# Expert routing in a six-stage fp32 model kernel: seven of eight sequences prepared during the last attention groups, and unread turns of the unit matrix on TensorE

### What is the reference?

```python
def _L0_ffn_ref(x, norm_w, gate_w, gate_b, w1, b1, w2, b2):
    ...
    TOP_K = 4
    B, S, H = x.shape            # 8, 128, 256
    M = B * S
    E = gate_w.shape[0]          # 16 experts
    xf = x.reshape(M, H)
    t = xf * jax.lax.rsqrt(jnp.mean(xf * xf, axis=-1, keepdims=True) + EPS) * norm_w
    logits = t @ gate_w.T + gate_b
    vals, idx = jax.lax.top_k(logits, TOP_K)
    gates_k = jax.nn.softmax(vals, axis=-1)
    G = jnp.zeros((M, E), x.dtype).at[jnp.arange(M)[:, None], idx].set(gates_k)
    h = jnp.einsum('mh,eoh->emo', t, w1) + b1[:, None, :]
    a = jnp.minimum(h[..., ::2], LIMIT)
    b = jnp.clip(h[..., 1::2], -LIMIT, LIMIT)
    act = a * jax.nn.sigmoid(ALPHA * a) * (b + 1.0)
    y = jnp.einsum('emi,edi->emd', act, w2) + b2[:, None, :]
    delta = jnp.einsum('me,emd->md', G, y)
    return x + delta.reshape(B, S, H)
...
    x = _layernorm(x + _L0_ffn_ref(x, ...), axis=-1)
```

### What was edited?

- Drain of B: unread turns of the unit matrix (`keep_warm`, into a bank of PSUM that nobody reads) go ahead of the last three groups' turns (8, 12 and 3) and ahead of the mixing of two of them (3 each).
- ScalarE squares sequences 0 to 6 two groups earlier and takes their Ln and Exp within the drain; only sequence 7 follows behind. VectorE scales sequences 0 to 2 ahead of the last layer norm and 3 to 6 right behind it, then sequence 7. The logits come in two parts (six sequences, then two), interleaved with the turns, and VectorE picks by part.
- 10 unread turns stand ahead of the turning of the sequences, 8 behind each of the four first look-ups.
- The token slots are four tiles of their own, at the same addresses; the look-ahead stays at four blocks.
- The bias products of the first half and their addition move from behind the last block to just ahead of it.
- 56 unread turns go ahead of the turning of the first half for the state space layer.

```diff
+            def keep_warm(n, to):
+                for i in range(n):
+                    tr(PS[:, to, (i % 4) * P:(i % 4 + 1) * P], ident, ident)
...
+                    if i >= total:
+                        keep_warm((8, 12, 3)[i - total], 1)
                     if 2 <= i < total + 2:
                         run("turn_p", i - 2)
                     if 3 <= i:
                         run("project", i - 3)
                     if i < total:
                         run("scores", i)
+                    if total <= i < total + 2:
+                        keep_warm(3, 1)
                     if 2 <= i < total + 2:
                         run("mix", i - 2)
...
+            keep_warm(10, 5)
+            for b in range(4):
+                turn_normed(b)
+            pe.wait_ge(sem("d_moe"), 48)
+            logits_of(0)
+            logits_of(1)
+            turn_normed(4)
+            turn_normed(5)
+            logits_of(2)
+            logits_of(3)
+            turn_normed(6)
+            logits_of(4)
+            logits_of(5)
+            turn_normed(7)
+            logits_of(6)
+            logits_of(7)
...
-            for j in range(AHEAD):
+            for j in range(FIRST):
                 rows_of(j)
+                keep_warm(8, 1)
             turn_rows(0)
             hidden(0)
...
+                if j == NBLK - 1:
+                    bias_products(0)
                 if j + 1 < NBLK:
                     turn_rows(j + 1)
                 if 0 < j < NBLK:
                     hidden(j)
                 if j > 0:
                     outputs(j - 1)
...
             pe.wait_ge(sem("C_ye"), at("C_ye", NBLK))
+            keep_warm(56, 3)
             turn_half(0)
...
-                    if g == 3 and last:
-                        squares_of(range(NB - 1))
+                    if g == 1 and last:
+                        squares_of(range(NB - 1)).then_inc(sem("C_r"), 1)
+                    if g == 2 and last:
+                        inv_rms8(slice(0, NB - 1), 1)
...
             squares_of([NB - 1]).then_inc(sem("C_r"), 1)
-            act.activation(ssq8, ssq8, ACT.Ln, scale=1.0 / D, bias=eps_ln[:, 0:1]).then_inc(sem("C_r"), 1)
-            act.wait_ge(sem("C_r"), at("C_r", 2))
-            act.activation(ssq8, ssq8, ACT.Exp, scale=-0.5).then_inc(sem("C_r"), 1)
+            inv_rms8(slice(NB - 1, NB), 4)
...
+                    if g == 3 and last:
+                        dve.wait_ge(sem("C_r"), at("C_r", 3))
+                        normed_tokens(range(3))
                     if g == 3 and not first:
                         before["layernorm"](NB - 1 if entering else b - 1)
...
-            dve.wait_ge(sem("C_r"), at("C_r", 3))
-            for b in range(NB):
-                dve.scalar_tensor_tensor(t_tok[:, b, :], X[:, b, :], ssq8[:, b:b + 1], norm_w, ALU.mult, ALU.mult)\
-                   .then_inc(sem("C_t"), 1)
+            normed_tokens(range(3, NB - 1))
+            dve.wait_ge(sem("C_r"), at("C_r", 6))
+            normed_tokens(range(NB - 1, NB))
...
+            pick(range(0, 6), 0)
+            pick(range(6, NB), 1)
+            ts(mask, picked[:, :, 0:NE], 3e38, None, ALU.is_equal).then_inc(sem("C_mk"), 1)
...
+                if j == NBLK - 1:
+                    add_bias(0)
...
-            add_bias(0)
             add_outputs(0)
             normalise_half(0)
             add_bias(1)
```

More of the change, by code:

```diff
@@ L31 @@
 W_SLOTS, X_SLOTS, Y_SLOTS = 7, 4, 3
-AHEAD = 4
+FIRST, AHEAD = 4, 4
 DI = 512
@@ L61 @@
     "B": dict(ATTEND, v=2 * NB, sm=2 * GROUPS, kvp=1, kvt=1, kvr=2, kvc=1, kve=1),
-    "C": dict(y=NBLK, rs=4, ln=NB, tt=NB, lg=1, tT=4, e=1, t=NB, lgs=1, g=1, xt=1, q=1, tq=1, sc=1, tp=NBLK, pv=NBLK,
+    "C": dict(y=NBLK, rs=4, ln=NB, tt=NB, lg=2, tT=4, e=1, t=NB, lgs=1, g=1, xt=1, q=1, tq=1, sc=1, tp=NBLK, pv=NBLK,
               to=NBLK, qabs=NBLK, qt=NBLK, exp=NBLK, rope=NBLK, u=NBLK, max=NBLK, on=NBLK, pt=NBLK, lna=NBLK, v=1, sm=1,
@@ L79, with looked_up @@
 ORDER = "ABCDKEF"
+def looked_up(j):
+    return range(FIRST + j, min(NBLK, FIRST + j + 1))
 def physical(name):
@@ L281, in build @@
         t_tok = place(area_2, 2048, NB, D)
-        x_in = place(area_2, 4096, X_SLOTS, D)
+        x_in = [place(area_2, 4096 + D * i, D) for i in range(X_SLOTS)]
         x_turned = place(area_2, 5120, 2, KD, P)
@@ L750, in turn_rows @@
                 for k in range(KD):
-                    ins = tr(PS[:, to, k * P:(k + 1) * P], x_in[:, j % X_SLOTS, k * P:(k + 1) * P], ident)
+                    ins = tr(PS[:, to, k * P:(k + 1) * P], x_in[j % X_SLOTS][:, k * P:(k + 1) * P], ident)
                 b = j - 1
@@ L776, in outputs, with bias_products @@
                 ins.then_inc(sem("C_y"), 1)
+            def bias_products(half):
+                pe.wait_ge(sem("C_id"), at("C_id", NBLK))
+                pe.wait_ge(sem("C_sum"), at("C_sum", 4 * half))
+                for b in range(4 * half, 4 * half + 4):
+                    ins = mm(bank(6 + b % 4 // 2, 2, D)[:, b % 2, :], gatesT[0:NE, b * P:(b + 1) * P], b2_all[0:NE, :],
+                             start=True, stop=True)
+                ins.then_inc(sem("C_gb"), 1)
             for n, count in (("lna", NB), ("ot", NB * NG), ("on", NB * NG), ("pt", NB * NG), ("exp", NB * NG),
@@ L780, in _, with turn_normed @@
                 pe.wait_ge(sem("B_" + n), at("B_" + n, count))
-            for b in range(NB):
+            def turn_normed(b):
                 pe.wait_ge(sem("C_t"), at("C_t", b + 1))
@@ L786, in _, with logits_of @@
                 ins.then_inc(sem("C_tt"), 1)
-            pe.wait_ge(sem("d_moe"), 48)
-            for b in range(NB):
+            def logits_of(b):
                 if b % 2 == 0:
@@ L791, in _ @@
                 for k in range(KD):
-                    ins = mm(bank(4, NB, NE)[:, b, :], tT[:, k, b * P:(b + 1) * P], gate_wT[:, k, :],
+                    ins = mm(bank(4 + b // 6, NB, NE)[:, b, :], tT[:, k, b * P:(b + 1) * P], gate_wT[:, k, :],
                              start=k == 0, stop=k == KD - 1)
-            ins.then_inc(sem("C_lg"), 1)
+                if b in (5, 7):
+                    ins.then_inc(sem("C_lg"), 1)
+            keep_warm(10, 5)
[14 more added lines that the diff above has]
+            logits_of(7)
             pe.wait_ge(sem("C_mk"), at("C_mk", 1))
@@ L808, in _ @@
             for j in range(NBLK + 1):
-                if j + AHEAD < NBLK:
-                    rows_of(j + AHEAD)
+                for later in looked_up(j):
+                    rows_of(later)
+                if j == NBLK - 1:
+                    bias_products(0)
                 if j + 1 < NBLK:
@@ L816, in _ @@
                     outputs(j - 1)
[L817 to L823, removed]
+            bias_products(1)
             def turn_half(half):
@@ L1255, in squares_of, with inv_rms8 @@
                 return ins
+            def inv_rms8(some, n):
+                act.wait_ge(sem("C_r"), at("C_r", n))
+                act.activation(ssq8[:, some], ssq8[:, some], ACT.Ln, scale=1.0 / D, bias=eps_ln[:, 0:1])\
+                   .then_inc(sem("C_r"), 1)
+                act.wait_ge(sem("C_r"), at("C_r", n + 1))
+                act.activation(ssq8[:, some], ssq8[:, some], ACT.Exp, scale=-0.5).then_inc(sem("C_r"), 1)
             act.wait_ge(sem("eps"), 3)
@@ L1285, in _ @@
             squares_of([NB - 1]).then_inc(sem("C_r"), 1)
-            act.wait_ge(sem("C_r"), at("C_r", 1))
-            act.activation(ssq8, ssq8, ACT.Ln, scale=1.0 / D, bias=eps_ln[:, 0:1]).then_inc(sem("C_r"), 1)
-            act.wait_ge(sem("C_r"), at("C_r", 2))
-            act.activation(ssq8, ssq8, ACT.Exp, scale=-0.5).then_inc(sem("C_r"), 1)
+            inv_rms8(slice(NB - 1, NB), 4)
             for i in range(4):
@@ L1704, in fetch_rows @@
                     pool.wait_ge(sem("C_xr"), at("C_xr", j - X_SLOTS + 1))
-                pool.indirect_dma_start(x_in[:, j % X_SLOTS, :], None, t_rows,
+                pool.indirect_dma_start(x_in[j % X_SLOTS], None, t_rows,
                                         bass.IndirectOffsetOnAxis(ap=token_ids[:, j:j + 1], axis=0))\
@@ L1722, in _ @@
                         pool.wait_ge(sem("C_y"), at("C_y", NBLK - NBLK % W_SLOTS))
+                        pool.wait_ge(sem("C_xr"), at("C_xr", NBLK))
                     for b in range(4 * half, 4 * half + 4):
@@ L2049, in sequence_dve, with signed_weights, normed_tokens @@
                         it["reciprocal"](m, (g - 1) % 2)
+                    if g == 2 and last:
+                        signed_weights()
                     if g == 2 and not first:
                         before["residual"](NB - 1 if entering else b - 1)
+                    if g == 3 and last:
+                        dve.wait_ge(sem("C_r"), at("C_r", 3))
+                        normed_tokens(range(3))
                     if g == 3 and not first:
                         before["layernorm"](NB - 1 if entering else b - 1)
+            def signed_weights():
```

(34 more changed lines are left out.)

### Where does the old version spend its time?

How to read it: one execution, slowest core, us unless ns; L and a number is a source line. 1 busy time by engine, 2 the same in 40 slices (tenths; PEclk the granted TensorE clock), 3 DMA queues, 4 the chain that set the end, 5 groups by cost and what they waited for, 6 DMA issues and landing times. The chain is left out here.

```text
span 1289.4 us, 21139 instructions
## 1 busy us (share of the span) xinstructions
PE 1185.3 (92%) x6157; PEld 856.0 (66%) x6157; DVE 897.9 (70%) x1921; ACT 712.3 (55%) x1901; POOL 587.4 (46%) x608
## 2 busy tenths in 40 slices
PE   6899999999967999966999899999799999999797
PEld 5678877777746899932655455644476676765586
DVE  5256666777747999858997699678567777775432
ACT  2466656666641333326997699555455555554532
POOL 0244343444304566673992499232344444443422
PEclk9899999999967999969999999999899999999899
DMA  8600006000006899943000300200000000000000
GB/s 323 194 2 1 1 1 244 11 1 1 1 33 225 287 339 342 323 140 146 1 1 1 132 1 1 99 1 1 0 2 1 1 1 1 1 1 1 1 17 16
DMA packets 29605, 93.12 MB, mean 72 GB/s; under 512 B 6464, under 2 KB 16592, under 8 KB 27088
## 3 DMA queue, kind: packets, MB, share of 16 engines
q0 software_dynamic: 10560, 47.42, 11.1%
q1 hardware_dynamic: 18960, 44.59, 9.3%
HBM read 83.67 MB, written 10.29 MB: 73 GB/s over the span
## 5 line engine op out<-in xcount | busy, mean ns | idle before, releaser
L1739 POOL TENSOR_TENSOR area_sb<-area_sb 128x512 f32<-128x512 f32 x128 | 162.9, 1291 | 65.4 <-DMA area_sb<-b_rows 56.7
L2340 DVE TENSOR_TENSOR_SCAN area_sb<-PS,area_sb 128x512 f32<-128x512 f32 x128 | 153.5, 1217 | 7.4 <-ACT PS L1431 1.7
L923 PE MATMUL PS<-area_sb,consts_sb 128*128 128x512 f32 x256 | 132.6, 603 | 0.0
L1797 POOL TENSOR_TENSOR area_sb<-area_sb,small_sb 128x1024 f32<-128x1024 f32 x32 | 72.6, 2268 | 116.4 <-DVE small_sb L2429 115.6
L915 PEld LDWEIGHTS PS<-consts_sb,area_sb 128*128 128x128 f32 x512 | 66.3, 146 | 81.3 <-issue 58.3
L1639 POOL TENSOR_TENSOR area_sb<-area_sb 128x256 f32<-128x256 f32 x65 | 48.1, 741 | 156.4 <-DVE area_sb L1974 156.4
L1439 ACT ACTIVATE area_sb<-PS,area_sb 128x512 f32<-128x512 f32 x128 | 87.8, 686 | 12.8 <-PE PS L915 10.0
L765 PE MATMUL PS<-area_sb 128*128 128x128 f32 x752 | 93.3, 278 | 0.5 <-issue 0.5
L915 PE MATMUL PS<-consts_sb,area_sb 128*128 128x128 f32 x512 | 79.9, 282 | 13.6 <-DVE area_sb L2340 9.7
L1431 ACT ACTIVATE PS<-area_sb,small_sb 128x512 f32<-128x512 f32 x128 | 87.6, 685 | 7.5 <-DVE area_sb L2340 7.4
L765 PEld LDWEIGHTS PS<-area_sb 128*128 128x128 f32 x752 | 89.3, 195 | 1.1 <-issue 0.9
(11 more groups left out here) (374 smaller groups left out, 2941.2 us busy)
## 6 DMA issues: line engine op xcount, KB each, us to landing
area_sb<-b_rows SPq DMA_DIRECT2D x8, 1024.0 KB, 5.8
y_rows<-area_sb SPq DMA_DIRECT2D x47, 128.0 KB, 5.2
area_sb<-a_wqnT SPq DMA_DIRECT2D x1, 2048.0 KB, 11.4
area_sb<-a_wout SPq DMA_DIRECT2D x1, 2048.0 KB, 18.2
area_sb<-b_wo SPq DMA_DIRECT2D x1, 2048.0 KB, 12.8
area_sb<-e_wq SPq DMA_DIRECT2D x1, 2048.0 KB, 11.2
area_sb<-e_wo SPq DMA_DIRECT2D x1, 2048.0 KB, 17.2
area_sb<-w_ug SPq DMA_DIRECT2D x1, 2048.0 KB, 8.0
```

Of the source, the lines that this page charges most:

```text
L923: mm(PS[:, t, :], ident, h_scaled[(4 * s + t) % 3], start=s == 0, stop=s == NS - 1).then_inc(sem("D_sum"), 1)
L1739: pool.tensor_tensor(drive[:, m, :], dtu[:, m, :], b_rep[s // 4][:, s % 4, :], ALU.mult)\
L1797: pool.tensor_tensor(p, p, rinv[:, slot, :].unsqueeze(2).broadcast_to([P, HG, 2 * P]), ALU.mult)\
L2340: dve.tensor_tensor_scan(state[:, MD * (s % 2) + m, :], PS[:, 4 + i % 2, :], drive[:, m, :], 0.0, ALU.mult, ALU.add).then_inc(sem("D_h"), 1)
```

### What were the times without the change?

| what | value |
|---|---|
| median of 3 runs | 1286.62 us |
| profiled execution: time, span | 1291.29 us, 1289.4 us |
| mean granted TensorE clock | 0.956 |
| busy share of the span: TensorE, VectorE, ScalarE, GpSimd | 92%, 70%, 55%, 46% |

### What did the forecast say?

Around the routing, half-clock TensorE and a chain from last layer norm to first expert block were taken to bind, no engine full. -2.2 + 0.6 - 4 - 0.4 - 2.5 = -8.5, some bias back: 1278 us, range 1271 to 1284.

### Did it help?

The edit hardly moved the run time (-0.34%).

The changed kernel takes 1285.08 us (median of 20 executions, 1282.04 to 1288.42); the kernel before, run beside it 20 times, takes 1290.61 us (1284.77 to 1295.94). The ratio is 0.9966, with a 95% interval of 0.9952 to 0.9980: 4.4 us less, between 2.6 and 6.2 (the two medians by themselves differ by 5.5 us). The 1286.62 us of the kernel before was the median of the first three of these twenty; only four of the twenty were shorter.

A forecast was written before the change was run, and what follows sets the result against it.

The forecast's parts named there:

- The preparation saves 4 us: Last layer norm to mask, 12.8 us: only sequence 7's steps left afterwards, about 9 us counted, a saving of 4.
- The drain of the attention saves 1.6 us net: End of the attention: unread turns there can save 2.2 us at full clock; VectorE's early scalings give back about 0.6.
- The three early scalings: VectorE's scalings ahead of the last layer norm: claimed to give back about 0.6 us.
- The table's steps gain 0.4 us of clock: Short block table steps behind the picks: claimed to gain some 0.4 us of clock.
- The first block comes out even: First expert block: products fall from 3.55 to 1.95 us, against 1 to 2 us of turns on the path.
- The early bias costs a bit through the last block: End of the experts: bias products delay the last block by up to 1.8 us; outputs waited 3.47 for gathers anyway.
- The 56 turns ahead of the state space layer give 2.5 us: They fit TensorE's idle 9 us; first products 9.85 us become 6.9 at full clock, 2.5 counted as gathers bind next.
- the blocks behind pass a shift on: Expert blocks behind the first keep TensorE and DMA full, so whatever starts them earlier shifts all that follows.

### Why was the prediction wrong?

**The main cause of the measured outcome.** The kernel became 4.4 us faster because unread turns kept TensorE at full clock where it had run at half; the reordering of the routing (sequences 0 to 6 prepared early, logits and picks in two parts) gives nothing by itself. The changed kernel without its turns took 1291.16 us, ratio 1.0006 [0.9986, 1.0026] to the kernel before, against 0.9966 [0.9952, 0.9980] with them. The reordering alone, bias in its old place, had 0.9997 [0.9978, 1.0015]; the turns alone, in two runs, 0.9937 [0.9911, 0.9962] and 0.9969 [0.9950, 0.9987]. These two have the bias in its old place too. With the bias moved forward, as in the change, the turns without the reordering had 0.9992 [0.9973, 1.0010]: in that setting the gain needed both, the turns and the reordering. The places, by the traces of the changed kernel with its turns and without them: the logits took 4.9 us in all against 7.2, the first expert block's products 2.02 against 3.39, and the state space layer's first products 8.61 against 10.05.

The forecast was 8.5 us less, 1278 us with 1271 to 1284; measured were 4.4 us less and 1285.08 us. By steps:

- **The starting point.** The sum was taken from a median of three, 1286.62 us. Twenty executions of the same kernel beside the changed one gave 1290.61. That is 4 of the 7 us by which the forecast missed; the other 3 are the size of the gain, 5.5 us between the medians (4.4 by the ratio) for 8.5. From 1290.61 the same sum would have given 1282 us.
- **The preparation saves 4 us: mis-sized, and wrong about its condition.** It counted VectorE's and ScalarE's steps and took TensorE's clock for granted: it called TensorE at half clock from the drain to the first block, where the window of the turning and logits (375 to 380 us) had 0.73. Between the last layer norm and the mask (the marking of the four picks) the kernel before needed 12.6 and 12.2 us. With preparation and turns it was 9.8, 10.7, 10.7 and 10.9 us, so 1 to 3 us less. With preparation and without turns it was 12.7 us, twice. The lost time is in the logits. Before, the turning of all eight sequences and all logits stand back to back on TensorE, and both traces of it show the clock coming back for them (32 instructions in 4.13 and 3.85 us). The preparation splits them into four groups of eight, interleaved with turning; without unread turns these took 1.73 to 1.89 us each at a granted clock of 0.50, 7.2 us together. The saved steps and the lost clock cancel. That the splitting itself keeps the clock down is argued, not shown: the clock came back in four of the five traces with the unsplit stretch and in neither of the two with the split one and no turns, but the fifth unsplit one (turns alone, first trace) ran at 0.50 for 10.3 us without a pause, and one of the split ones had 6.8 us without a pause at half clock.
- **The drain of the attention saves 1.6 us net: up to that, by luck.** From the first layer norm of the first attention to the last of the second it took 276.9 us before, and 275.4 to 275.6 with turns; but a second trace of the unchanged kernel had 275.1 and kept full clock there by itself. The turns make the good case regular, they don't improve on it. Without turns it was long in two of four traces (276.9 and 276.7, the others 275.1 and 275.2), with them in none of seven. The three early scalings cost 0.1 us ahead of the last norm (counted: 0.6): from the last projection's start to the norm's there are 3.34 us with them and 3.26 without, both at full clock.
- **The table's steps gain 0.4 us of clock: nothing.** They ran at 0.50 in the changed kernel too; from the mask to the weights' indices every trace has 6.5 to 6.6 us.
- **The first block comes out even: it gained 1.5 us.** Its products did fall from 3.55 to 2.02 us, and the eight turns ahead of it, counted at 1 to 2 us, cost nothing net: from the mask to its first product there were 14.8 us before and after, as the look-ups had become shorter at full clock (0.49 us for 0.80).
- **The early bias costs a bit through the last block: right that it costs, wrong in where, and without a number.** The sum names it ("some of the bias back") and gives it no size: 1286.62 less 8.5 is already 1278. The last block came 1.5 us earlier than before where the blocks ahead of it came 4.5 us earlier, so 3 us were lost there; but the additions wait for the gathers (5.08 us), so that isn't on the path: from the first block to the turning of the first half there were 170.1 us with the bias early and late. The cost is in the clock. The early bias lets the 56 turns start sooner, and they end ahead of a wait (1.65, 3.31 and 5.03 us). With the bias late the turning and first products up to the second set took 8.8 to 9.1 us in three traces; with turns and the early bias 10.6, 11.5 and 11.6; without the 56 turns 11.2 to 12.6. So 1.5 to 3 us of the turns' gain are given back. The times point the same way: the changed kernel with the bias late had 0.9942 [0.9921, 0.9962], 3.1 us below the changed one, in intervals that just overlap; turns and early bias without the preparation had 0.9992 [0.9973, 1.0010], so next to nothing was left of the turns' gain.
- **The 56 turns ahead of the state space layer give 2.5 us: about 1 in the traces, nothing that the times show.** Without them the changed kernel had 0.9969 [0.9954, 0.9983], and 11.5 us for that stretch against 10.6. With the bias late the counted 2.5 us would have been near: 8.8 to 9.1 us with them against 11.2 to 12.4.

What was right: that the blocks behind pass a shift on. The cadence of 3.09 us for a block was the same before and after, and the 1.5 us of the first block were still there at the last issue of weights. The Trainium skill, "TensorE: Matmul & The Clock Gate", "What's actually happening", says that "the default state is throttled, and activity releases the throttle"; the two traces of the unchanged kernel agree, with the clock coming back in the solid stretch of turns and logits (0.73 and 0.81 in the window of it), while the two of the reordering without turns don't bear it out: TensorE was busy for 4.40 and 5.00 of the 5 us from 375 to 380 and stayed at 0.50.

What stays open: the preparation's share once the turns are there. With the bias late it is 0.9942 against 0.9937 and 0.9969 for the turns alone, with the bias early 0.9966 against 0.9992: between nothing and 3 us; the traces show 1.2 to 2.3 us. Nor is it settled whether the early bias costs 1.5 to 3 us, as the traces have it, or more, or what it would cost with no wait behind the turns. The turns in the drain, the ten ahead of the turning and those in the look-ups never ran apart from each other, so their shares are known from the traces only.

### What carries over to other kernels?

Before a chain with TensorE in it is split to overlap it, look at the granted clock of the solid stretch that is broken up, and count its parts at half clock too: here that took back all that the split had saved. Unread turns were worth most where they ran up to the next real work, so whatever moves their start (here a bias moved forward by a block) moves their worth; look for the idle time behind them. Take a base from as many executions as the effect needs: here single traces of the same instructions differed by 3 us in one stretch.

### What did the runs show of the hardware?

The same instructions met different clocks. The kernel before reached its first layer norm at 94.1 us in one trace and at 95.9 in the other, with these windows (length; busy us of TensorE, its weight loads, VectorE, ScalarE and GpSimd, with instructions; granted clock, DMA share, GB/s) of the first and of the second trace:

```profile
50.00:60.00 10.00, 6.34 (x40) 4.05 (x37) 0.76 (x2) 3.61 (x9) 1.86 (x3) 1.00 0.08 30
60.00:70.00 10.00, 8.31 (x56) 6.84 (x56) 5.88 (x16) 6.17 (x24) 3.55 (x5) 1.00 0.00 0
```

```profile
50.00:60.00 10.00, 6.34 (x34) 3.92 (x31) 0.76 (x2) 3.34 (x8) 1.84 (x3) 0.80 0.06 20
60.00:70.00 10.00, 8.56 (x49) 6.88 (x48) 4.63 (x13) 4.43 (x18) 2.48 (x3) 0.86 0.00 0
```

TensorE was busy for 6.34 us in 50 to 60 both times, but at a granted clock of 1.00 that was 40 instructions and at 0.80 it was 34. The scatter is 1.8 us here and 3.1 us with the turns alone (15.2 and 12.1 us from the last layer norm to the mask). The Trainium skill, "TensorE: Matmul & The Clock Gate", "What's actually happening", calls the slow phase at the start of a kernel run-variable; these traces show such a scatter in the middle of one. The second surprise is what a short wait behind the turns did: behind 72 of them at full clock and 3.31 us of waiting, the next eight turns took 1.97 us, where they took 1.31 us right behind 56.
